# Keys and queries of the next chunk are projected on either side of the second scores

## The chip, the cores and the metric

One core of a Trainium2 chip runs the kernel. The metric is the device time of one execution in microseconds (us); lower is better.

## The reference

The reference, cut to what matters here, is cross attention and then a mixture of experts, on 32 sequences of 64 tokens with 256 features:

```python
h = _layernorm(x)                                # x: (32, 64, 256)
q, k, v = proj(h, Wq, bq), proj(ctx, Wk, bk), proj(ctx, Wv, bv)   # 16 heads of 16
scores = jnp.where(attend, clip(einsum('bhsd,bhtd->bhst', q, k) / 4, -50, 50), -50)
probs = jax.nn.softmax(scores, axis=-1)
delta = rs * (merge_heads(probs @ v) @ Wo.T + bo)
x = x + _layernorm(delta) * ln_gamma + ln_beta
# experts: 8, the two best by their gates, and one shared one
t = _layernorm(x)
out = x + experts_of_top2(t) + gelu(t @ ws_d.T + bs_d) @ ws_u.T + bs_u
```

## The kernel before

The 2048 tokens go through attention in eight chunks (0 to 7) of 256 tokens, which are four sequences each, and then through the experts in four groups of 512. In chunk c TensorE computes the scores of two sequences, the keys and queries of chunk c + 1, the scores of the other two sequences, and then the weighted values, the output projection of chunk c - 1, the values of chunk c + 1, the denominators and the transposes of chunk c + 2. ScalarE takes the exponentials (e_sb), and it places queries, keys and values into qbd, kt_sb and vbd, from which the next chunk's scores and weighted values are computed; VectorE caps the exponentials, divides, and adds the layer-normed result. There is one kt_sb, so the keys of chunk c + 1 can be placed only when the last scores of chunk c are done, and ScalarE places them behind the queries. Most projections are sums of three products of split operands (hi and lo parts), so they have twelve matmuls of 256 columns each. Every engine runs its own program in order and waits on semaphores.

Of the kernel before, what the change touches and what calls it, by code (L numbers as in the profile page):

```python
# [6 lines left out]
B, S, H = 32, 64, 256  # L7
# [4 lines left out]
P = 128  # L12
KT = H // P
CH = 256
NCH = TOK // CH
TPC = CH // P
BPC = CH // S
# [27 lines left out]
def xattn_moe(nc, x, ctx_t, mask_t, wq, wk, wv, wo, rows_bgb,  # L45
# [6 lines left out]
    with es:  # L52
        def sb(name, shape, dt=f32):
            return es.enter_context(nc.sbuf_tensor(name, shape, dt))
# [50 lines left out]
        ht_sb = sb("ht_sb", [P, KT, CH])  # L105
        ht_hi, ht_lo = sb("ht_hi", [P, KT, CH], f32r), sb("ht_lo", [P, KT, CH], f32r)

        kt_sb = sb("kt_sb", [P, KT, BPC, 2, S])

        qbd = sb("qbd", [P, 2, KT, 2, CH])  # L110
        vbd = sb("vbd", [P, 2, BPC, PAIRS, 2, HD])
# [14 lines left out]

        h2t_hi, h2t_lo = sb("h2t_hi", [P, 2, KT, GR], f32r), sb("h2t_lo", [P, 2, KT, GR], f32r)
        g_sb = sb("g_sb", [P, PM, GR])
        gc_hi, gc_lo = sb("gc_hi", [P, PM, GR], f32r), sb("gc_lo", [P, PM, GR], f32r)
        ctxn_hi, ctxn_lo = (gc_hi[:, m, :].rearrange("p (k t) -> p k t", k=KT) for m in range(2))  # L130
        wo_hi, wo_lo = (gc_hi[:, m, :].rearrange("p (k t) -> p k t", k=KT) for m in (2, 3))
# [158 lines left out]
        def _(pe):  # L290
# [41 lines left out]
            def queries(c):  # L332
                if c == 1:
                    pe.wait_ge(vbd_ready, 1)
                    pe.wait_ge(ht_ready, 2)
                    project(b_q, wq_sb, ht_sb, q_psum)
                else:
                    pe.wait_ge(ht_lo_ready, c - 1)
                    project_parts(b_q, wq_hi, wq_lo, ht_hi, ht_lo, q_psum)
# [33 lines left out]
            def scores(c, b0):  # L373

                if b0:
                    pe.wait_ge(e_ready, BPC * c + b0)
                for b in (b0, b0 + 1):
                    for hf in range(KT):
                        for r in range(2):
                            rows, o = slice(64 * r, 64 * r + 64), b % 2 * 256 + hf * P  # L380
                            done = matmul(b_s[r][:, o:o + P],
                                          kt_sb[rows, hf, b, :, :].rearrange("p r s -> p (r s)"),
                                          qbd[rows, c % 2, hf, :, b * S:(b + 1) * S])
                done.then_inc(s_psum, 1)

# [35 lines left out]
            def attend(c):  # L421
                nxt = c < NCH - 1
                if c:
                    pe.wait_ge(qt_ready, c)
                    pe.wait_ge(kt_ready, c)
                else:
                    pe.wait_ge(q0_ready, 2)
                    pe.wait_ge(k0_ready, 2)
                scores(c, 0)
                if c == 0:  # L430
                    transpose_h(1)
                    pe.wait_ge(attn_w_in, 16 * 2)
                    bias_through_wo()
                    queries(1)
                elif nxt:
                    keys(c + 1)
                    queries(c + 1)
                else:
                    transpose_h2(0)
                    transpose_h2(1)  # L440
                scores(c, 2)
                pe.wait_ge(vbd_ready, c + 1)
                weigh(c, 0)
                weigh(c, 1)
                if c:
                    project_out(c - 1)
                if nxt:
                    if c == 1:
                        pe.wait_ge(w_hi_ready, 3)
                        pe.wait_ge(w_rest, 1)  # L450
                    values(c + 1)
                else:
                    shared_and_gates(0)
                weigh(c, 2)
                weigh(c, 3)
                denominators(c)
                if c + 2 < NCH:
                    transpose_h(c + 2)
                elif not nxt:
                    logits_to_tokens(0)  # L460
# [184 lines left out]
        def _(act):  # L645
            def normalise(c):
                act.wait_ge(coef1, XB_OF[c])
                for t in range(TPC):
                    n = c * TPC + t
                    done = nc.scalar.activation(h_sb[:, t, :], tile(x_sb, c, t), ACT.Identity,  # L650
                                                bias=nmr1[:, n:n + 1], scale=rstd1[:, n:n + 1])
                done.then_inc(h_ready, 1)
# [20 lines left out]
                    done = place_q(c, slot, hf, b_q[:, hf * CH:(hf + 1) * CH])  # L673
                done.then_inc(qt_ready, 1)

            def place_k(hf, src):
                for par in range(2):
                    done = nc.scalar.activation(kt_sb[:, hf, :, par, :],  # L678
                                                src.rearrange("p (b s) -> p b s", s=S),
                                                ACT.Identity, bias=bk_par[:, hf, par:par + 1],  # L680
                                                scale=parity[:, par:par + 1])
                return done

            def take_k(c):
                act.wait_ge(k_psum, c)
                for hf in range(KT):
                    done = place_k(hf, b_k[:, hf * CH:(hf + 1) * CH])
                done.then_inc(kt_ready, 1)

            def take_v(c, rows=range(2)):  # L690
# [10 lines left out]
            def exp(c, b):  # L701
                act.wait_ge(s_psum, BPC // 2 * c + b // 2 + 1)
                if b > 1:
                    act.wait_ge(p_ready, BPC * c + b - 1)
                src = b_rows[:, :].rearrange("p (r b h q) -> p b r h q", r=2, b=2, h=KT)
                nc.scalar.activation(e_sb[:, b % 2, :].rearrange("p (h r q) -> p r h q", h=KT, r=2),  # L706
                                     src[:, b % 2], ACT.Exp, scale=SCORE_SCALE).then_inc(e_ready, 1)

            def attend(c):
                nxt = c < NCH - 1  # L710
                exp(c, 0)
                if c == 0:
                    take_ht(1)
                exp(c, 1)
                if not nxt:
                    take_h2t(0)
                    take_h2t(1)
                if c - 1 in OUT_PARTS:
                    round_ctxn(c - 1)
                if nxt and c - 1 in DELTA_IN:  # L720
                    square_y(DELTA_IN[c - 1])
                if c == OUT_PARTS[0]:
                    nc.scalar.activation(wo_hi, wo_sb[:, :, :], ACT.Copy).then_inc(wo_hi_ready, 1)
                if c < NCH - 2:
                    normalise(c + 2)
                elif nxt:
                    normalise2(0)
                    normalise2(1)
                exp(c, 2)
                exp(c, 3)  # L730
                if nxt:
                    take_q(c + 1, (c + 1) % 2)
                    take_k(c + 1)
                    if c == 0:
                        take_ht(2)
                    take_v(c + 1)
                    if 0 < c < NCH - 2:
                        take_ht(c + 2)
                else:
                    square_y(DELTA_IN[c - 1])  # L740
                    normalise2(2)
                    normalise2(3)
                    take_logits(0)
                    square_y(DELTA_IN[c])

            def round_ctxn(c):
                act.wait_ge(ctxn_ready, c + 1)
                act.wait_ge(o_psum, c)
                nc.scalar.activation(ctxn_hi, ctxn[:, :, :], ACT.Copy).then_inc(ctxn_hi_ready, 1)

            def square_y(c):
                act.wait_ge(p_nm2, c + 1)
                for t in range(TPC):
                    n = c * TPC + t
                    done = nc.scalar.activation(sq_sb[:, t * H:(t + 1) * H], tile(y_sb, c, t), ACT.Square,
                                                bias=nm2[:, n:n + 1], accum_out=sq2[:, n:n + 1])
                done.then_inc(squared, 1)
# [9 lines left out]
            def take_h2t(c):  # L767
                act.wait_ge(t2_psum, c + 1)
                nc.scalar.activation(h2t_hi[:, c // 2 % 2, :, c % 2 * CH:(c % 2 + 1) * CH],
                                     b_t2(c)[:, :].rearrange("p (k t) -> p k t", k=KT),  # L770
                                     ACT.Copy).then_inc(h2t_hi_ready, 1)
# [73 lines left out]
            nc.scalar.activation(table_in[:, :], dent[:, 0:1], ACT.Exp)  # L845
            act.wait_ge(bk_par_ready, 1)
            act.wait_ge(k_psum0[1], 1)
            place_k(1, b_k0[1][:, 0:CH]).then_inc(k0_ready, 1)
            take_ht(0)
            act.wait_ge(vbd_zeros, 1)  # L850
            take_v(0, range(1))
# [16 lines left out]
        def _(dve):  # L868
# [275 lines left out]
            dve.wait_ge(bk_par_ready, 1)  # L1144
            dve.wait_ge(k_psum0[0], 1)
            for par in range(2):
                done = V.tensor_scalar(kt_sb[:, 0, :, par, :],
                                       b_k0[0][:, 0:CH].rearrange("p (b s) -> p b s", s=S),
                                       parity[:, par:par + 1], bk_par[:, 0, par:par + 1], ALU.mult, ALU.add)
            done.then_inc(k0_ready, 1)  # L1150
# [273 lines left out]
```

## Time and profile before

| What | Value |
|---|---|
| Time, median of 3 runs (lowest to highest) | 167.75 us (167.09 to 167.94) |
| Profiled execution: its own time | 167.28 us |
| Profiled execution: span of the trace | 165.5 us |
| PE (TensorE matmul) busy | 159.1 us, 96% |
| PEld (weight load) busy | 133.8 us, 81% |
| DVE (VectorE) busy | 134.1 us, 81% |
| ACT (ScalarE) busy | 126.0 us, 76% |
| POOL (GpSimd) busy | 76.8 us, 46% |
| Granted TensorE clock, mean | 0.997 of full speed |

The span is a little shorter than the time of the same execution, as it covers only the instructions. The attention fills the span from about 13 to 99 us: the first scores of chunk 0 start at 13.17 us, those of chunk 1 at 23.68 and those of chunk 7 at 89.67. Matmuls are pipelined and their ends are modelled, so the starts of successive matmuls say more than their durations do.

### The profile page before, as it was taken

The page shows a single profiled execution, that of the slowest core. Times are in us where ns is not written, and L with a number is a line of the kernel's source. Part 1 is how long each engine was busy: PE and PEld are TensorE (multiplying, and loading weights), DVE is VectorE, ACT ScalarE, POOL GpSimd, SP SyncE. Part 2 cuts the span into 40 slices and gives each one's busy share as a digit, 9 for nine tenths or more (in the row PEclk, how much of TensorE's full clock was granted, in tenths as well). Part 3 has the DMA queues.
Part 4 walks back from the last instruction along what each step waited for, and adds up shares of the span by engine and source line. Part 5 has one row for each costly group of instructions (what it writes and reads, how often), then busy time and mean ns, then how long its engine had stood idle before and what let it go on. Part 6 is the DMA issues. An engine that isn't in the chain of part 4 may idle for free.

```text
span 165.5 us, 4468 instructions
## 1 busy us (share of the span) xinstructions
PE 159.1 (96%) x1714; PEld 133.8 (81%) x1714; DVE 134.1 (81%) x387; ACT 126.0 (76%) x263; POOL 76.8 (46%) x124
## 2 busy tenths in 40 slices
PE   7999999999999999999998799999999999999992
PEld 5687869879799799798996668869887987797791
DVE  0868848989899999999996799899976963795663
ACT  3186796996999989999999999579587958735710
POOL 2443295785482784883877034616260740024000
PEclk9999999999999999999999999999999999999998
DMA  5999530020020010000000000000030011003003
GB/s 172 375 309 362 207 127 4 2 67 0 6 63 4 0 63 4 4 0 6 0 6 0 0 4 0 0 4 0 2 127 4 0 63 64 0 4 115 14 0 127
DMA packets 7220, 9.55 MB, mean 58 GB/s; under 512 B 672, under 2 KB 5152, under 8 KB 7200
## 3 DMA queue, kind: packets, MB, share of 16 engines
q1 hardware_dynamic: 6704, 8.69, 15.4%
q10 hardware_dynamic: 496, 0.59, 1.0%
q8 instruction: 13, 0.21, 0.5%
q14 instruction: 7, 0.06, 0.1%
HBM read 7.18 MB, written 2.10 MB: 56 GB/s over the span
## 4 chain that ended last, share of the span: by engine, by line
PE 62%; DVE 15%; ACT 10%; issue 5%; POOL 3%; DMA 2%; SPq 0%; POOLq 0%
PE bank L292 23%; PE bank_s L292 18%; PE bank L555 13%; DVE p_sb L903 3%; DVE y_sb L949 3%; DMA wk_sb<-in_wk 2%; ACT kt_sb L678 2%; ACT qbd L666 2%; PE bank L479 2%; ACT e_sb L706 2%; PE bank L542 1%; DVE ctxn L918 1%; DVE y_sb L956 1%; DVE ctxn L924 1%; PE bank L304 1%
## 5 line engine op out<-in xcount | busy, mean ns | idle before, releaser
L706 ACT ACTIVATE e_sb<-bank_s 128x512 f32<-128x512 f32 x32 | 17.5, 597 | 5.1 <-PE bank_s L292 4.9
L292 PE MATMUL bank_s<-qbd,kt_sb 64*128 64x128 f32 x256 | 18.6, 284 | 1.2 <-ACT kt_sb L678 0.9
L903 DVE TENSOR_SCALAR p_sb<-e_sb,e_cap 128x512 f32<-128x512 f32 x32 | 18.4, 606 | 1.4 <-ACT e_sb L706 1.2
L292 PEld LDWEIGHTS bank_s<-qbd,kt_sb 64*128 64x128 f32 x256 | 15.6, 187 | 4.4 <-issue 3.0
L678 ACT ACTIVATE kt_sb<-bank,bk_par,const_sb 128x256 f32<-128x256 f32 x30 | 14.8, 601 | 4.4 <-DVE bk_par L1136 4.4
L797 ACT ACTIVATE g_sb<-bank_s,const_sb 128x512 f32<-128x512 f32 x16 | 10.9, 685 | 6.2 <-PE bank_s L292 6.1
L555 PE MATMUL bank<-wup_hi,gc_hi 128*128 128x256 f32 x60 | 15.0, 286 | 0.0
L666 ACT ACTIVATE qbd<-bank,bq_place,const_sb 128x256 f32<-128x256 f32 x30 | 14.6, 576 | 0.2 <-PE bank L292 0.2
L555 PE MATMUL bank<-wup_lo,gc_hi 128*128 128x256 f32 x60 | 14.7, 283 | 0.0
L1205 POOL TENSOR_TENSOR ctx_lo<-ctx_sb,ctx_hi 128x512 fp32r<-128x512 f32 x6 | 7.7, 1282 | 12.3 <-DVE ctx_hi L890 9.1
L292 PE MATMUL bank_s<-h2t_hi,wdn_hi 128*128 128x512 f32 x32 | 13.3, 417 | 0.0
L1089 DVE TENSOR_TENSOR g_sb<-g_sb,bank 128x512 f32<-128x512 f32 x10 | 6.4, 684 | 7.9 <-PE bank_s L292 4.5
L696 ACT ACTIVATE vbd<-bank 64x256 f32<-64x256 f32 x32 | 12.3, 383 | 0.6 <-PE bank L292 0.3
L292 PE MATMUL bank_s<-h2t_hi,wdn_lo 128*128 128x512 f32 x32 | 12.6, 394 | 0.0
L292 PE MATMUL bank_s<-h2t_lo,wdn_hi 128*128 128x512 f32 x32 | 12.6, 393 | 0.0
L1324 POOL TENSOR_TENSOR e<-base_e,dl 128x4 f32<-128x4 f32 x4 | 4.0, 1009 | 17.5 <-DVE dl L1034 17.5
L555 PEld LDWEIGHTS bank<-wup_hi,gc_hi 128*128 128x128 f32 x60 | 11.3, 189 | 0.2
L802 ACT ACTIVATE gc_hi<-g_sb 128x512 fp32r<-128x512 f32 x16 | 9.8, 632 | 2.1 <-DVE g_sb L1089 2.1
L555 PEld LDWEIGHTS bank<-wup_lo,gc_hi 128*128 128x128 f32 x60 | 11.3, 188 | 0.0
L1214 POOL TENSOR_TENSOR x_sb<-x_sb,bgb_sb 128x512 f32<-128x512 f32 x8 | 10.7, 1343 | 0.6
L949 DVE SCALAR_TENSOR_TENSOR y_sb<-y_sb,mvo,bgb_sb 128x256 f32<-128x256 f32 x16 | 10.8, 712 | 0.1
L292 PE MATMUL bank<-p_sb,vbd 128*32 128x64 f32 x512 | 10.5, 222 | 0.0
(182 smaller groups left out, 488.6 us busy)
## 6 DMA issues: line engine op xcount, KB each, us to landing
ctx_sb<-in_ctx_t SPq DMA_DIRECT2D x8, 256.0 KB, 2.6
out_y<-y_sb SPq DMA_DIRECT2D x7, 256.0 KB, 2.2
x_sb<-in_x SPq DMA_DIRECT2D x1, 1024.0 KB, 5.7
x_sb<-in_x SPq DMA_DIRECT2D x1, 512.0 KB, 6.4
wdn_sb<-in_wdn SPq DMA_DIRECT2D x1, 512.0 KB, 6.4
wup_sb<-in_wup SPq DMA_DIRECT2D x1, 512.0 KB, 6.9
bgb_sb<-in_rows_bgb SPq DMA_DIRECT2D x1, 384.0 KB, 5.5
x_sb<-in_x ACTq DMA_DIRECT2D x1, 256.0 KB, 3.7
```

Of the source, the lines that this page charges most:

```text
L292: return nc.tensor.matmul(o, w, m, start=first, stop=last)
L555: return nc.tensor.matmul(o, w, m, start=False, stop=last, skip_group_check=True)
L666: done = nc.scalar.activation(qbd[:, slot, hf, j, :], src, ACT.Identity, bias=bq_place[:, hf, j:j + 1], scale=place[:, j:j + 1])
L678: done = nc.scalar.activation(kt_sb[:, hf, :, par, :], src.rearrange("p (b s) -> p b s", s=S), ACT.Identity, bias=bk_par[:, hf, par:par + ...
L696: done = nc.scalar.activation(to[S * par:S * par + S, n, par], src[S * n:S * n + S, par], ACT.Copy)
L706: nc.scalar.activation(e_sb[:, b % 2, :].rearrange("p (h r q) -> p r h q", h=KT, r=2), src[:, b % 2], ACT.Exp, scale=SCORE_SCALE).then_inc ...
L797: nc.scalar.activation(g_sb[:, m, :], b_d[m % 2][:, :], ACT.Gelu, bias=vec_sb[:, C_BD + m:C_BD + m + 1]).then_inc(g_ready, 1)
L802: nc.scalar.activation(gc_hi[:, m, :], g_sb[:, m, :], ACT.Copy).then_inc(gc_hi_ready, 1)
L903: V.tensor_scalar(p_sb[:, b, :, :, :].rearrange("p h j s -> p (h j s)"), e_sb[:, b % 2, :], e_cap[:, bass.ds(c * BPC + b, 1)], E_LO, ALU.m ...
L949: done = V.scalar_tensor_tensor(tile(y_sb, c, t), tile(y_sb, c, t), mvo[:, t, 0:1], gamma_sb, ALU.subtract, ALU.mult)
L1205: G.tensor_tensor(ctx_lo[:, c % 2, :, :], ctx_sb[:, c % 2, :, :], ctx_hi[:, c % 2, :, :].bitcast(f32), ALU.subtract).then_inc(ctx_lo_ready, 1)
L1214: G.tensor_tensor(chunk(x_sb, c).rearrange("p (t d) -> p t d", d=H), chunk(x_sb, c).rearrange("p (t d) -> p t d", d=H), beta_sb.unsqueeze( ...
```

## The change

kt_sb becomes a pair of buffers: the first is the old one, the second lies in the half of g_sb that the attention doesn't use. In chunks 1 to 6 TensorE computes the second scores between the next chunk's keys and its queries. ScalarE places the next keys ahead of the last two exponentials; the normalisation of chunk c + 2 goes behind the exponentials (ahead of them still in chunk 0), and the squares (square_y) behind the placing of the queries. In chunk 6 the values of chunk 7 are no longer placed; that is done in chunk 7, behind its first two exponentials and ahead of round_ctxn and take_h2t.

```diff
-        kt_sb = sb("kt_sb", [P, KT, BPC, 2, S])
+        kt_first = sb("kt_sb", [P, KT, BPC, 2, S])
...
+        kt_sb = (kt_first, g_sb[:, 0:PM // 2, :].rearrange("p m t -> p (m t)")
+                 .rearrange("p (h b r s) -> p h b r s", h=KT, b=BPC, r=2))
...
                 elif nxt:
                     keys(c + 1)
-                    queries(c + 1)
                 else:
                     transpose_h2(0)
                     transpose_h2(1)
                 scores(c, 2)
+                if c and nxt:
+                    queries(c + 1)
                 pe.wait_ge(vbd_ready, c + 1)
                 weigh(c, 0)
                 weigh(c, 1)
...
                 exp(c, 1)
                 if not nxt:
+                    take_v(c)
+                if c - 1 in OUT_PARTS:
+                    round_ctxn(c - 1)
+                if nxt:
+                    take_k(c + 1)
+                else:
                     take_h2t(0)
                     take_h2t(1)
-                if c - 1 in OUT_PARTS:
-                    round_ctxn(c - 1)
-                if nxt and c - 1 in DELTA_IN:
-                    square_y(DELTA_IN[c - 1])
                 if c == OUT_PARTS[0]:
                     nc.scalar.activation(wo_hi, wo_sb[:, :, :], ACT.Copy).then_inc(wo_hi_ready, 1)
+                if c == 0:
+                    normalise(2)
+                exp(c, 2)
+                exp(c, 3)
+                if 0 < c < NCH - 2:
+                    normalise(c + 2)
+                if nxt:
+                    take_q(c + 1, (c + 1) % 2)
+                if c - 1 in DELTA_IN:
+                    square_y(DELTA_IN[c - 1])
                 if c < NCH - 2:
-                    normalise(c + 2)
+                    take_v(c + 1)
+                    take_ht(c + 2)
                 elif nxt:
                     normalise2(0)
                     normalise2(1)
-                exp(c, 2)
-                exp(c, 3)
-                if nxt:
-                    take_q(c + 1, (c + 1) % 2)
-                    take_k(c + 1)
-                    if c == 0:
-                        take_ht(2)
-                    take_v(c + 1)
-                    if 0 < c < NCH - 2:
-                        take_ht(c + 2)
                 else:
-                    square_y(DELTA_IN[c - 1])
                     normalise2(2)
```

## Rows read from the trace of the kernel before

**Rows 1.** PE's waits, whole span: what waited, its releaser, total us, times, longest.

```profile
PE bank_s L292 <- ACT kt_sb L678: 0.9, 2, 0.5
```

**Rows 2.** Timeline of PE in chunk 4: start and duration in us, then the instructions.

```profile
58.06 0.39 PE L292 MATMUL bank<-ctx_hi,wk_hi 128*128 128x256 f32 x1
58.29 0.28 PE L292 MATMUL bank<-ctx_lo,wk_hi 128*128 128x256 f32 x1
...
60.78 0.28 PE L292 MATMUL bank<-ht_lo,wq_hi 128*128 128x256 f32 x1
60.90 0.28 PE L292 MATMUL bank<-ht_hi,wq_lo 128*128 128x256 f32 x1
61.11 1.16 PE L292 MATMUL bank_s<-qbd,kt_sb 64*128 64x128 f32 x16
```

**Rows 3.** Timeline of ACT around the start of chunk 7.

```profile
89.39 1.58 ACT L696 ACTIVATE vbd<-bank 64x256 f32<-64x256 f32 x4
...
92.92 0.65 ACT L749 ACTIVATE gc_hi<-ctxn 128x512 fp32r<-128x512 f32 x1
```

More of the change, by code:

```diff
@@ L381, in scores @@
                             done = matmul(b_s[r][:, o:o + P],
-                                          kt_sb[rows, hf, b, :, :].rearrange("p r s -> p (r s)"),
+                                          kt_sb[c % 2][rows, hf, b, :, :].rearrange("p r s -> p (r s)"),
                                           qbd[rows, c % 2, hf, :, b * S:(b + 1) * S])
@@ L674, in take_q, with place_k @@
                 done.then_inc(qt_ready, 1)
-            def place_k(hf, src):
+            def place_k(c, hf, src):
                 for par in range(2):
-                    done = nc.scalar.activation(kt_sb[:, hf, :, par, :],
+                    done = nc.scalar.activation(kt_sb[c % 2][:, hf, :, par, :],
                                                 src.rearrange("p (b s) -> p b s", s=S),
@@ L686, in take_k @@
                 for hf in range(KT):
-                    done = place_k(hf, b_k[:, hf * CH:(hf + 1) * CH])
+                    done = place_k(c, hf, b_k[:, hf * CH:(hf + 1) * CH])
                 done.then_inc(kt_ready, 1)
@@ L847, in _ @@
             act.wait_ge(k_psum0[1], 1)
-            place_k(1, b_k0[1][:, 0:CH]).then_inc(k0_ready, 1)
+            place_k(0, 1, b_k0[1][:, 0:CH]).then_inc(k0_ready, 1)
             take_ht(0)
@@ L1146, in _ @@
             for par in range(2):
-                done = V.tensor_scalar(kt_sb[:, 0, :, par, :],
+                done = V.tensor_scalar(kt_sb[0][:, 0, :, par, :],
                                        b_k0[0][:, 0:CH].rearrange("p (b s) -> p b s", s=S),
```

## The prediction

> TensorE bounds the attention. In chunks 1 to 6 its matmuls follow one another almost without a gap, and over the whole span it waits for ScalarE's keys only twice, 0.9 us in all, ahead of the first scores of chunks 1 and 7 [rows 1]. So an earlier kt_sb can give back at most those 0.9 us, and the exponentials that come earlier have no other wait on TensorE to remove.
>
> The change adds no matmul, but more borders between kinds of them. Within a projection the starts lie 0.12 us apart; where scores follow a projection the step is 0.21 us, and behind scores the projection's first step is 0.23 us [rows 2]. Keys and queries were one run with two such borders; now the scores split it, and there are four. That is 0.09 + 0.11 = 0.2 us in each of six chunks, 1.2 us in all, on the engine that sets the pace.
>
> Chunk 7 gives some of the gain away: placing its values took 1.58 us ahead of its exponentials [rows 3], and it now stands between them and the rounding of ctxn, which would then end about when it did, though the chunk starts half a microsecond earlier. So of the 0.9 us only the 0.4 us of chunk 1 count for certain. The second scores now have only the keys ahead of them, some 1.4 us, to hide two exponentials of about 1.1 us; it should just do. The sum is 167.75 - 0.4 - 0.2 (part of chunk 7's) + 1.2 = 168.35 us.
>
> The strongest way to a time that isn't slower is that the borders cost nothing more in the new order, since the values and weights are loaded ahead; then only the removed waits count, and the time is 167.0 us.
>
> I predict 168.3 us, with a range of 167.1 to 169.6 us. The chances are 0.15 for faster by over 0.5%, 0.47 for within 0.5%, and 0.38 for slower by over 0.5%.

## The result and the profile after

The changed kernel is slightly slower.

| What | Before | After |
|---|---|---|
| Time, median (lowest to highest), 22 runs each | 167.62 us (167.09 to 168.11) | 168.12 us (167.91 to 169.01) |
| Ratio to before, 95% interval | | 1.0043 (1.0030 to 1.0056) |
| Profiled execution: its own time | 167.28 us | 168.53 us |
| Profiled execution: span of the trace | 165.5 us | 166.7 us |
| PE busy | 159.1 us | 160.9 us |
| DVE busy | 134.1 us | 133.8 us |
| ACT busy | 126.0 us | 126.2 us |

The ratio stands for 0.72 us; the two traces lie 1.2 us apart. The traces can be compared stage by stage, since every chunk begins with its first scores. A stage is the time from one such start on TensorE to the next; chunk 7 ends where the transposes of the logits start.

| Stage | Before, us | After, us | Difference |
|---|---|---|---|
| start to the scores of chunk 0 | 13.17 | 13.49 | +0.32 |
| chunk 0 | 10.51 | 10.06 | -0.45 |
| chunks 1, 2, 3, 4, 5 | 11.21, 11.20, 10.88, 10.91, 10.90 | 11.37, 11.38, 11.08, 11.10, 11.10 | +0.93 together |
| chunk 6 | 10.89 | 10.51 | -0.38 |
| chunk 7 | 9.19 | 10.06 | +0.87 |
| behind it | 66.64 | 66.55 | -0.09 |

The first row is no work of the change: it touches nothing in that stage, whose length lay between 12.88 and 13.60 us over the traces of this study. Without it the traces differ by 0.9 us.

PE's waits of the kernel after, whole span (what waited, its releaser, total us, times, longest), answer to [rows 1]: the waits for the keys are gone, and two small ones are new, for vbd and for the logits.

```profile
PE bank L294 <- DVE dent L1131: 1.2, 1, 1.2
PE bank L294 <- DVE gc_hi L992: 0.5, 1, 0.5
PE bank L501 <- ACT lg_sb L791: 0.3, 1, 0.3
PE bank L294 <- ACT vbd L699: 0.3, 1, 0.3
PE bank_s L294 <- ACT e_sb L709: 0.2, 1, 0.2
```

The timeline of PE in chunk 5 of the kernel after answers to [rows 2]. The columns are start, duration, then the instructions. Read the starts: 0.12 us apart inside a projection (73.58 to 73.69), 0.21 us from the last key matmul to the scores (70.99 to 71.20), 0.22 us for the first step of the queries (72.29 to 72.51), and 0.22 us from the queries to the weighted values (73.69 to 73.91). None of these lines is followed by an idle time in brackets, so the profile shows no wait. The entry with a star is the shape in which a matmul uses TensorE's array: 128*128 for the projections, 64*128 for the scores, which start in pairs, and 128*32 for the weighted values.

```profile
68.48 1.16 PE L294 MATMUL bank_s<-qbd,g_sb 64*128 64x128 f32 x16
69.57 0.39 PE L294 MATMUL bank<-ctx_hi,wk_hi 128*128 128x256 f32 x1
69.80 0.28 PE L294 MATMUL bank<-ctx_lo,wk_hi 128*128 128x256 f32 x1
...
70.99 0.28 PE L294 MATMUL bank<-ctx_hi,wk_lo 128*128 128x256 f32 x1
71.20 1.16 PE L294 MATMUL bank_s<-qbd,g_sb 64*128 64x128 f32 x16
72.29 0.38 PE L294 MATMUL bank<-ht_hi,wq_hi 128*128 128x256 f32 x1
72.51 0.28 PE L294 MATMUL bank<-ht_lo,wq_hi 128*128 128x256 f32 x1
...
73.58 0.28 PE L294 MATMUL bank<-ht_lo,wq_hi 128*128 128x256 f32 x1
73.69 0.28 PE L294 MATMUL bank<-ht_hi,wq_lo 128*128 128x256 f32 x1
73.91 0.65 PE L294 MATMUL bank<-p_sb,vbd 128*32 128x64 f32 x32
```

ACT at the start of chunk 7 in the kernel after answers to [rows 3]. The rounding of ctxn (gc_hi L754) starts at 93.84 us, 3.75 us behind the chunk's first scores at 90.09; before it was 3.25 us behind them (92.92 less 89.67).

```profile
91.30 1.09 ACT L709 ACTIVATE e_sb<-bank_s 128x512 f32<-128x512 f32 x2 [1.20 <-PE bank_s L294]
92.27 1.54 ACT L699 ACTIVATE vbd<-bank 64x256 f32<-64x256 f32 x4
93.84 0.63 ACT L754 ACTIVATE gc_hi<-ctxn 128x512 fp32r<-128x512 f32 x1
94.49 1.09 ACT L774 ACTIVATE h2t_hi<-bank 128x512 fp32r<-128x512 f32 x2
```

PE in chunk 7 of the kernel after shows what follows from it, in brackets.

```profile
92.44 1.16 PE L294 MATMUL bank_s<-qbd,g_sb 64*128 64x128 f32 x16 [0.16 <-ACT e_sb L709]
93.86 0.97 PE L294 MATMUL bank<-p_sb,vbd 128*32 128x64 f32 x32 [0.27 <-ACT vbd L699]
95.34 1.66 PE L294 MATMUL bank<-gc_hi 128*128 128x256 f32 x12 [0.51 <-DVE gc_hi L992]
...
100.15 0.41 PE L501 MATMUL bank<-const_sb,lg_sb 8*128 8x8 f32 x4 [0.33 <-ACT lg_sb L791]
```

### The profile page after: what moved, and what is told of

Its sections match the earlier page's. It is cut to its first block, busy times and chain, and to the rows that moved or that the text cites. A ratio compares the mean times of both kernels' runs of the same rounds, so it can differ in the third digit from the quotient of the medians.

```text
span 166.7 us, 4468 instructions
## 1 busy us (share of the span) xinstructions
PE 160.9 (97%) x1714; PEld 135.1 (81%) x1714; DVE 133.8 (80%) x387; ACT 126.2 (76%) x263; POOL 75.1 (45%) x124
## 4 chain that ended last, share of the span: by engine, by line
PE 91%; ACT 5%; DVE 1%; issue 1%
PE bank L294 46%; PE bank_s L294 24%; PE bank L558 13%; PE bank L306 3%; PE bank L482 2%; PE bank L545 1%; ACT h_sb L768 1%; PE bank L548 1%; ACT e_sb L709 1%; PE bank L501 1%; ACT h2t_hi L774 1%; ACT vbd L699 1%; ACT sq_sb L760 1%; PE bank_s L558 1%; PE bank L508 1%
## 5 line engine op out<-in xcount | busy, mean ns | idle before, releaser
L908 DVE TENSOR_SCALAR p_sb<-e_sb,e_cap 128x512 f32<-128x512 f32 x32 | 21.2, 699 | 0.8 <-ACT e_sb L709 0.7
L681 ACT ACTIVATE kt_sb<-bank,bk_par,const_sb 128x256 f32<-128x256 f32 x14 | 6.8, 560 | 5.2 <-PE bank L294 5.2
L294 PEld LDWEIGHTS bank<-p_sb,vbd 128*32 128x32 f32 x512 | 7.9, 109 | 3.2 <-issue 0.7
L1100 DVE TENSOR_TENSOR gc_lo<-g_sb,gc_hi 128x512 fp32r<-128x512 f32 x16 | 10.0, 684 | 0.0
L954 DVE SCALAR_TENSOR_TENSOR y_sb<-y_sb,mvo,bgb_sb 128x256 f32<-128x256 f32 x16 | 9.7, 643 | 0.0
```

The lines of the kernel that those rows point to most:

```text
L294: return nc.tensor.matmul(o, w, m, start=first, stop=last)
L908: V.tensor_scalar(p_sb[:, b, :, :, :].rearrange("p h j s -> p (h j s)"), e_sb[:, b % 2, :], e_cap[:, bass.ds(c * BPC + b, 1)], E_LO, ALU.m ...
L954: done = V.scalar_tensor_tensor(tile(y_sb, c, t), tile(y_sb, c, t), mvo[:, t, 0:1], gamma_sb, ALU.subtract, ALU.mult)
L1100: V.tensor_tensor(gc_lo[:, m, :], g_sb[:, m, :], gc_hi[:, m, :].bitcast(f32), ALU.subtract).then_inc(gc_lo_ready, 1)
```

## The experiments

My theory was that the new borders between scores and projections cost TensorE about 0.2 us in each of chunks 1 to 6, and that chunk 7 pays for its late values. The main rival was that the longer chunks come from ScalarE's new order or from the second key buffer.

### TensorE's order alone put back

```diff
                 elif nxt:
                     keys(c + 1)
+                    queries(c + 1)
...
                 scores(c, 2)
-                if c and nxt:
-                    queries(c + 1)
```

> The changed kernel, with TensorE's order alone put back: the next chunk's queries stand directly behind its keys again, ahead of the second scores; ScalarE's order and the second key buffer stay as changed. If the borders between scores and projections cost TensorE its time (my theory), chunks 1 to 6 each get 0.19 us shorter (chunks 2 to 5 back to 11.20, 10.88, 10.91 and 10.90 us from one chunk's first scores to the next), 1.1 us in all, and the time is about 167.0 us, ratio 0.996. If ScalarE's and VectorE's new order or the place of the second key buffer makes the chunks longer (the rival), they stay at 11.38, 11.08, 11.10 and 11.10 us and the time stays at 168.1 us.

Measured: 167.25 us (10 runs), ratio 0.9993 (0.9972 to 1.0014). Chunks 1 to 4 took 11.17, 11.20, 10.87 and 10.91 us, the lengths of the kernel before. Chunk 5 took 11.41 us instead of 10.90, as its weighted values and output projection came late: the two caps of the exponentials ahead of them took 3.00 us on VectorE, beside two long GpSimd operations, and TensorE waited 0.26 us for the lo part of ctxn. Chunks 6 and 7 took 10.32 and 10.15 us; in chunk 7 TensorE waited 1.29 us for the lo part of ctxn, where it waited 0.57 us in the kernel before. Chunks 1 to 4 came back as the theory wanted and the rival did not. The time came back only in part: the ratio was forecast at 0.996 and is 0.9993, with chunks 5 and 7 longer than in the kernel before.

### Chunk 7's values placed in chunk 6 again

```diff
                 if not nxt:
-                    take_v(c)
...
                 elif nxt:
                     normalise2(0)
                     normalise2(1)
+                    take_v(c + 1)
```

> The changed kernel, with the placing of the values of chunk 7 moved from chunk 7 to the end of chunk 6, behind the two normalisations there. If their 1.5 us on ScalarE between the exponentials and the rounding of ctxn make chunk 7 longer (my theory), the stretch from its first scores to the transposes of the logits falls from 10.06 us to about 9.2 to 9.5 us, the waits for vbd and for the logits go, and the time is about 167.4 us. The rival is that other things set chunk 7, the division on VectorE above all (ctxn was ready at 92.5 us, and its rounding at 93.8 us was only 1.3 us behind): then no more than 0.3 us comes back and the time is about 167.9 us.

Measured: 168.01 us (10 runs), ratio 1.0034 (1.0014 to 1.0055). Chunk 7 took 9.41 us against 10.06 us, and the waits for vbd and for the logits are gone: the stage behaves as the theory said. ScalarE now places the values (90.06 us) while it would otherwise wait for the chunk's first scores, and rounds ctxn at 92.68 us instead of 93.84. The time was forecast at 167.4 us and missed that: it can't be told from that of the full change (1.0043), as the intervals overlap. The trace's span is 166.3 us, 0.4 us shorter.

### TensorE's new order alone, in the kernel before

```diff
                 elif nxt:
                     keys(c + 1)
-                    queries(c + 1)
...
                 scores(c, 2)
+                if c and nxt:
+                    queries(c + 1)
```

> The kernel before, with TensorE's new order alone: in chunks 1 to 6 the second scores stand between the next keys and queries; one key buffer and ScalarE's old order stay. Borders as the cause: chunks 1 to 6 get 0.2 us longer each, also where TensorE waits for nothing, 1.2 us in all, so about 168.8 us, ratio 1.007. The rival, that ScalarE's order is the cause: TensorE's chunks keep 11.2 and 10.9 us and the time stays at 167.6 us, unless a new wait shows in the trace.

Measured: 168.39 us (10 runs), ratio 1.0067 (1.0046 to 1.0088), 1.1 us. With one key buffer and ScalarE's old order, chunks 2 to 5 took 11.37, 11.09, 11.10 and 11.09 us, those of the changed kernel within 0.01 us. Chunk 1 took 11.56 us, 0.19 us more than in the changed kernel: its second scores came 0.39 us behind the last key matmul (26.08 to 26.47) instead of 0.21, right behind the end of ScalarE's first two exponentials at 26.41. Chunk 6 took 10.66 us and chunk 7 9.18 us. So the order on TensorE is enough for the longer chunks, and with ScalarE's old order chunk 1 pays a little more. PE's waits in this run:

```profile
PE bank_s L292 <- ACT kt_sb L679: 0.4, 1, 0.4
PE bank_s L292 <- ACT e_sb L707: 0.3, 1, 0.3
```

There is one wait for keys left, of chunk 1. The 0.5 us wait ahead of chunk 7 [rows 1] has gone without a second buffer: TensorE came to chunk 7 at 90.44 us, where it had been ready at 89.17, and ScalarE's keys were done at 90.30 us, where they had been at 89.53: TensorE no longer outran ScalarE.

### Two more borders in each chunk

```diff
+            def split_scores(c):
+                pe.wait_ge(e_ready, BPC * c + 2)
+                score(c, 2)
+                half_queries(c + 1, 0)
+                score(c, 3).then_inc(s_psum, 1)
+                half_queries(c + 1, 1).then_inc(q_psum, 1)
...
-                scores(c, 2)
                 if c and nxt:
-                    queries(c + 1)
+                    split_scores(c)
+                else:
+                    scores(c, 2)
```

> The changed kernel, with the second scores of chunks 1 to 6 cut in two and half of the query projection between them: keys, scores of one sequence, half the queries, scores of the other, the other half of the queries. The same matmuls, with two more borders in each chunk. If each pair of borders costs 0.2 us (my theory), chunks 2 to 5 go from 11.38, 11.08, 11.10, 11.10 us to 11.58, 11.28, 11.30, 11.30 us and the time is about 169.3 us, ratio 1.010. If it is the separation of keys from queries that cost its 0.2 us once, and not every border, the chunks and the time stay at 168.1 us.

Measured: 170.43 us (4 runs), ratio 1.0204 (1.0159 to 1.0249). Both the time and the chunks missed the forecast (169.3 us, ratio 1.010). Chunks 2 to 5 took 11.77, 11.47, 11.50 and 11.50 us, 0.39 or 0.40 us more than in the changed kernel, where I had expected 0.20. PE in chunk 5 of this run:

```profile
72.06 0.28 PE L294 MATMUL bank<-ctx_hi,wk_lo 128*128 128x256 f32 x1
72.27 0.72 PE L294 MATMUL bank_s<-qbd,g_sb 64*128 64x128 f32 x8
72.92 0.38 PE L294 MATMUL bank<-ht_hi,wq_hi 128*128 128x256 f32 x1
73.14 0.28 PE L294 MATMUL bank<-ht_lo,wq_hi 128*128 128x256 f32 x1
...
73.61 0.28 PE L294 MATMUL bank<-ht_hi,wq_lo 128*128 128x256 f32 x1
73.82 0.71 PE L294 MATMUL bank_s<-qbd,g_sb 64*128 64x128 f32 x8
74.47 0.39 PE L294 MATMUL bank<-ht_hi,wq_hi 128*128 128x256 f32 x1
```

The steps at the borders are as before (0.21 and 0.22 us). The other 0.2 us is in the scores: eight matmuls take 0.65 us from start to the next start (72.27 to 72.92), sixteen take 1.09 us, and twice 0.65 is 0.21 us more than 1.09. Inside a run the pairs of score matmuls start 0.11 us apart, but the first step of the run takes 0.21 us (72.27 to 72.48), and so does the last, from the last pair to the projection (72.71 to 72.92). So each border costs in two steps, the one into the new kind of matmul and the one behind it, 0.19 to 0.20 us together. The forecast counted one of the two steps only. Two more borders cost 0.39 us, and the separation of keys from queries isn't what costs.

### Both put back

The edits are those of the first two experiments together.

> The changed kernel, with both put back: TensorE's order (queries behind keys) and the placing of chunk 7's values, at the end of chunk 6. ScalarE's keys ahead of the last exponentials and the second key buffer stay. If the two costs are separate (my theory), the borders' 1.1 us and most of chunk 7's 0.9 us go and the saved waits of 1.0 us stay: chunks 2 to 4 of 11.20, 10.88 and 10.91 us, chunk 7 of about 9.3 us, and a time 0.6 to 0.9 us below that of the kernel before, ratio 0.995. If chunk 7's longer stretch only hides a wait that would come anyway behind it (the rival), the time is that of the run with TensorE's order alone put back, ratio 0.999.

Measured: 167.59 us (12 runs) beside 167.60 us of the kernel before, ratio 0.9996 (0.9976 to 1.0017). Chunks 1 to 5 took 11.20, 11.17, 10.92, 10.91 and 10.90 us. The time was forecast 0.6 to 0.9 us below that of the kernel before and missed that. Chunk 6 took 10.32 us, but chunk 7 10.19 us instead of 9.3 us: here the rival was right. With TensorE no longer late, its second scores of chunk 7 wait for ScalarE, which works without a pause from the second exponentials of chunk 6 (83.39 us) on. ACT, and then PE:

```profile
87.15 2.08 ACT L766 ACTIVATE h_sb<-y_sb,nmr,rstd 128x256 f32<-128x256 f32 x4
89.12 1.55 ACT L698 ACTIVATE vbd<-bank 64x256 f32<-64x256 f32 x4
90.69 1.09 ACT L708 ACTIVATE e_sb<-bank_s 128x512 f32<-128x512 f32 x2
```

```profile
91.83 1.16 PE L294 MATMUL bank_s<-qbd,g_sb 64*128 64x128 f32 x16 [1.28 <-ACT e_sb L708]
```

Chunks 6 and 7 together take 20.51 us here, 20.47 us with TensorE's order alone put back, and 20.08 us in the kernel before.

### Scores over all 128 partitions

```diff
-                                          kt_sb[c % 2][rows, hf, b, :, :].rearrange("p r s -> p (r s)"),
-                                          qbd[rows, c % 2, hf, :, b * S:(b + 1) * S])
+                                          kt_sb[c % 2][:, hf, b, :, :].rearrange("p r s -> p (r s)"),
+                                          qbd[:, c % 2, hf, :, b * S:(b + 1) * S])
```

> The changed kernel, with the score matmuls over all 128 partitions instead of 64 of them, as many as before, so that they use the array in the same shape as the projections; it sums over two groups of heads, so it computes other scores. Each scores stretch grows, since two matmuls on two halves of the array no longer run side by side: from 1.09 us to 1.5 to 2.2 us. If the border is the change of the array's shape (my theory), the start of the first scores matmul is about 0.12 us behind the last key matmul's start instead of 0.21 us, and the projection's first step behind scores is 0.12 us instead of 0.23 us, still with the change from one precision to another. If precision or the semaphore waits at the border cost (the rival), 0.21 and 0.23 us stay.

Measured: 176.92 us (one run). Sixteen score matmuls take 1.71 us (73.88 to 75.59) instead of 1.09 us. PE in chunk 5 of this run:

```profile
73.39 0.66 PE L306 MATMUL bank<-const_sb,h_sb 128*128 128x128 f32 x4
73.88 1.95 PE L294 MATMUL bank_s<-qbd,g_sb 128*128 128x128 f32 x16
75.59 0.37 PE L294 MATMUL bank<-ctx_hi,wk_hi 128*128 128x256 f32 x1
75.79 0.28 PE L294 MATMUL bank<-ctx_lo,wk_hi 128*128 128x256 f32 x1
...
76.98 0.28 PE L294 MATMUL bank<-ctx_hi,wk_lo 128*128 128x256 f32 x1
77.10 1.96 PE L294 MATMUL bank_s<-qbd,g_sb 128*128 128x128 f32 x16
```

The way into the scores lost its extra: 0.12 us from the last key matmul instead of 0.21, and 0.49 us for the four transposes ahead of the first scores instead of 0.59. The way out seems to keep most of it, 0.20 us instead of 0.23 for the projection's first step. But the step ahead of that one must be read with it, and a view of a narrow window shows it: the last score matmul starts at 75.56 us, and the first key matmul only 0.03 us behind it.

```profile
75.56 0.28 PE L294 MATMUL bank_s<-qbd,g_sb 128*128 128x128 f32 x1
75.59 0.37 PE L294 MATMUL bank<-ctx_hi,wk_hi 128*128 128x256 f32 x1
75.79 0.28 PE L294 MATMUL bank<-ctx_lo,wk_hi 128*128 128x256 f32 x1
```

The two steps together take 0.23 us, just what a step of the scores (0.11) and one of the projection (0.12) take inside their runs. With 64 rows they take 0.43 us, as shown below. So the way out lost its extra too, with precisions and semaphore waits as they were, and the theory holds for both. The length of the chunk says the same: chunk 5 took 12.10 us, 1.00 us more than in the changed kernel. Its two runs of scores have 16 steps of 0.11 us more, 1.8 us, and four borders of 0.2 us are gone.

## Why the prediction of 168.3 us was right, and which of its terms was not

The forecast was 168.3 us, from 167.1 to 169.6; measured were 168.12 us, 1.0043 times the time before (1.0030 to 1.0056).

**The main cause: one more change of the array's shape in each of chunks 1 to 6.** The prediction said that TensorE bounds the attention, that splitting keys and queries by the second scores puts more borders between kinds of matmuls into each of chunks 1 to 6, 0.2 us a chunk, and that this outweighs what the earlier keys bring. That held. In the traces chunks 1 to 5, which contain no wait of TensorE that the change removes, grew by 0.16 to 0.20 us each, 0.93 us together. With TensorE's new order alone in the kernel before, chunks 2 to 5 grew to the same lengths within 0.01 us (chunk 1 to 11.56 us), and the time rose to 168.39 us, ratio 1.0067 (1.0046 to 1.0088). With that order alone taken back from the changed kernel the time was 167.25 us, ratio 0.9993 (0.9972 to 1.0014). Neither ScalarE's new order nor the second key buffer is needed for the cost.

**How the 0.2 us came about: two errors that cancel.** The prediction priced a border at the one step into the new kind of matmul (0.09 us into the scores, 0.11 us behind them) and counted two borders more in a chunk. It left out the border that the change removes, from the second scores to the weighted values; two come in its place, from the scores to the queries and from the queries to the weighted values. (The first step into the weighted values is 0.20 us from the scores, 62.00 to 62.20 us in chunk 4 of the kernel before, and 0.22 us from the queries.) So there is one border more and not two, and it costs 0.2 us and not 0.1, since a second step is longer as well. The sum was the same. Where the second scores were cut in two, with half the queries between them, two borders were really added, and the chunks grew by 0.39 or 0.40 us, twice what the prediction's price gives.

**What the earlier keys bring.** The prediction counted at most the 0.9 us of waits for the keys, and only the 0.4 us ahead of chunk 1's first scores for certain. Chunk 0 did get 0.45 us shorter, and it did so in every kernel that kept the second buffer with ScalarE's keys ahead of its last exponentials and scores of 64 rows. The prediction also said that the exponentials have no wait on TensorE to remove. There was one, 0.27 us ahead of chunk 7's second scores; 0.16 us of it is left.

**Chunk 7: the term that missed.** The prediction said that placing the last values between the exponentials and the rounding of ctxn leaves that rounding about where it was in time, and kept 0.2 us as a gain there. The rounding did come where it said: 14.26 us behind chunk 6's first scores, 14.14 us before. But chunks 6 and 7 together went from 20.08 to 20.57 us, 0.49 us more; take off the 0.2 us of chunk 6's border, and the step is a loss of 0.3 us where a gain of 0.2 stood. What failed is that the prediction followed ScalarE's work only as far as the rounding. ScalarE now sat idle for 1.20 us ahead of chunk 7's first exponentials, a time in which it could place the values, and placed them afterwards; what stands behind the rounding came late by that much. The copy of the logits stood 18.74 us behind chunk 6's first scores in the kernel before and 19.93 us in the changed one:

```profile
97.52 0.59 ACT L786 ACTIVATE lg_sb<-bank 8x512 f32<-8x512 f32 x1
```

```profile
99.51 0.59 ACT L791 ACTIVATE lg_sb<-bank 8x512 f32<-8x512 f32 x1
```

TensorE waited 0.33 us for it, and 0.27 us for vbd, neither of which it did before. With the values placed in chunk 6 again both waits were gone, and chunk 7 took 9.41 us instead of 10.06. But with TensorE's order put back as well, it took 10.19 us, since the second scores then waited 1.28 us for the exponentials, which stood behind all of ScalarE's work: there ScalarE has no pause from the second exponentials of chunk 6 on. The 0.5 us wait for keys ahead of chunk 7 was thus not a price of the single buffer; in the kernel before with TensorE's new order alone it vanished too. By these rows ScalarE's whole work sets these two chunks once TensorE is early, and a wait taken away in one place comes back in the next.

**Why the sum still came out.** The terms were -0.4, -0.2 and +1.2 us, so +0.6. The traces give -0.45 (chunk 0), +1.1 (one border a chunk: 0.93 and 0.2 for chunk 6) and +0.3 (the rest of chunks 6 and 7), so +0.95 us; the ratio gives 0.72 us. The missed term of 0.5 us is small beside the range, and that the borders' term fits so well is in part luck, as said above. The strongest way to the other side, that borders cost nothing more in the new order, is refuted by the starts in the trace: 0.21 us into the scores and 0.22 us in the first step behind them, as before.

**The second scores behind the keys alone** had the keys' 1.6 us on TensorE (69.57 to 71.20 us in chunk 5; the prediction said 1.4) to hide two exponentials of 1.1 us together, and that did, as forecast: in chunks 1 to 6 the changed kernel has no wait for e_sb.

**What a border is.** It is the change of the array's shape, from the 128*128 of the projections to the 64*128 of the scores or back, and it shows in two steps. Between undisturbed matmuls the starts lie 0.12 us apart in a projection and 0.11 us, pair by pair, in a run of scores. On the way out of the scores in chunk 5 of the changed kernel, two steps take 0.21 and 0.22 us, 0.20 us too much together:

```profile
72.08 0.28 PE L294 MATMUL bank_s<-qbd,g_sb 64*128 64x128 f32 x2
72.29 0.38 PE L294 MATMUL bank<-ht_hi,wq_hi 128*128 128x256 f32 x1
72.51 0.28 PE L294 MATMUL bank<-ht_lo,wq_hi 128*128 128x256 f32 x1
```

On the way in they take 0.21 and 0.21 us (70.99, 71.20, 71.41). With scores that use all 128 partitions, like the projections, the two steps out took 0.03 and 0.20 us and the two steps in 0.12 and 0.12 us: nothing is left of the extra either way, and the chunk's length, 1.00 us more for 1.8 us more of score matmuls, fits four borders of 0.2 us gone. The Trainium skill, TensorEngine Tiling (Array Packing), Key Properties, says that changing the tiling mode drains TensorE; the trace agrees, with 0.2 us for each change.

The scores are plain f32 matmuls and the projections have rounded operands, so the step from one precision to the other was the rival. It costs nothing here: in the run with 128 rows it was still there. Neither does it in the experts' stage of the kernel before, with one shape throughout: the last f32 transpose starts at 104.60 us, the first split matmul at 104.62 and the second at 104.94, so the two steps take 0.34 us, as an undisturbed transpose (0.11) and an undisturbed split matmul (0.23) do.

**What else stays open.** With the values back in chunk 6 alone, the ratio of 1.0034 (1.0014 to 1.0055) can't be told from the full change's; the 0.65 us that chunk 7 gained is seen in the stage, not in the time. With TensorE's order alone put back, the ratio of 0.9993 (0.9972 to 1.0014) stands for less than the 1.1 us of the borders and the 0.4 us of the wait together would give, since chunk 5 was 0.5 us longer and chunks 6 and 7 0.4 us longer than in the kernel before. And the run with scores over 128 rows is a single one.

## What to carry to other kernels

On a TensorE that never waits, count the changes of the array's shape, those that an order removes as well as those that it adds: here each between projections and scores costs 0.2 us, and it must be read over two steps, not one. A reordering that makes a result ready earlier is worth only the waits that it removes. Where another engine has no pause, a wait for it isn't removed but moved; sum such a stage over all the engine's work, not over one dependency, and don't leave work behind a pause that could have held it. If the keys must come first, the queries might go where the shape changes anyway, as between the weighted values and the output projection; no run tried that.

## What the runs showed of the hardware

A change of the array's shape between 128*128 and 64*128 costs 0.19 to 0.20 us, half of it in the step into the new shape and half in the step behind. So a run of scores has a fixed price at its two ends: sixteen matmuls of 64 rows by 128 columns took 1.09 us and eight took 0.65 us. Inside the run a pair on the two halves of the array takes the 0.11 us of one matmul over 128 rows, so the two halves save half; with the borders that lie inside these times, sixteen took 1.09 us against 1.71 us over 128 rows, a third less.

VectorE's instructions stretch while long ones of GpSimd run, and the change moved that stretch. Two caps, whose median is 0.48 us each, took 2.86 us together in chunk 5 of the changed kernel while GpSimd's additions (1.28 us) and subtractions (1.35 us) ran:

```profile
70.71 2.86 DVE L908 TENSOR_SCALAR p_sb<-e_sb,e_cap 128x512 f32<-128x512 f32 x2
```

```profile
70.58 1.28 POOL L1219 TENSOR_TENSOR x_sb<-x_sb,bgb_sb 128x512 f32<-128x512 f32 x1
71.94 1.35 POOL L1262 TENSOR_TENSOR wup_lo<-wup_sb,wup_hi 128x512 fp32r<-128x512 f32 x1
```

In the kernel before the same two caps took 0.86 us, and the rounding of ctxn's lo part and the update of y_sb behind them took 1.77 and 1.90 us, in the changed kernel 0.68 and 0.87. Over the whole kernel the caps went from 18.4 to 21.2 us, while VectorE's busy time as a whole fell from 134.1 to 133.8 us. In the changed kernel that cost nothing, as chunk 5 grew like its neighbours; with TensorE's order alone put back, the same two caps took 3.00 us, and chunk 5 was 0.5 us longer than in the kernel before. The Trainium skill, SBUF — State Buffer, Terms, describes a port pair that VectorE and GpSimd arbitrate for, held for a whole instruction by the one while the other blocks; the rows above agree with that, as the first cap (70.71 to 72.14 us) ends 0.28 us behind the one GpSimd operation and the second (72.06 to 73.56) 0.27 us behind the other, but no run took the GpSimd work away.
